# Weight column sums for a folded layer norm: one DVE reduction of the whole block, or column-tiled matmuls with a small DVE reduction behind them

**Profiler page.** One profiled execution on the slowest core, in us unless ns is written; L12 is line 12 of the kernel. 1 busy time (PEld: TensorE's weight loads), 2 busy tenths in 40 slices (PEclk: granted clock), 3 DMA queues, 4 the chain that ended last, 5 costly groups with the idle time before them and its releaser, 6 DMA issues.

```text
span 2681.5 us, 35882 instructions; the slowest of 8 cores (2671.5 to 2681.5 us)
## 1 busy us (share of the span) xinstructions
PE 2367.0 (88%) x13177; PEld 1103.1 (41%) x13177; DVE 1262.2 (47%) x1878; ACT 742.5 (28%) x804; POOL 102.8 (4%) x200
## 2 busy tenths in 40 slices
PE   6798898959997889888988999999994779999991
PEld 3343333323443444444444444444442444444440
DVE  1999999982235666665666651001015521000115
ACT  4100000000002667666766850000014520000023
POOL 2000000000000000000000000000000000000000
PEclk9899999979998999999999999999997989999996
DMA  9677777806970000000001213555338645444339
GB/s 151 120 129 127 129 126 128 144 16 126 177 138 0 1 1 1 1 1 1 1 2 25 41 33 64 88 90 90 64 63 171 120 77 92 80 67 67 67 100 308
DMA packets 35204, 216.20 MB, mean 81 GB/s; under 512 B 5472, under 2 KB 5472, under 8 KB 11616
## 3 DMA queue, kind: packets, MB, share of 16 engines
q0 software_dynamic: 27792, 177.19, 39.4%
q1 hardware_dynamic: 7248, 36.73, 4.3%
HBM read 365.89 MB, written 25.19 MB: 146 GB/s over the span
## 4 chain that ended last, share of the span: by engine, by line
PE 59%; DVE 20%; DVEq 7%; ACT 5%; issue 4%; DMA 4%; POOL 0%; ACTq 0%; another core or an unknown queue 0%; POOLq 0%; SPq 0%
PE ps L662 16%; PE ps L719 15%; DVE WSUM L759 9%; PE ps L535 7%; PE ps L503 6%; PE ps L590 5%; DVE BST L822 4%; ACT P L1165 4%; PE ps L568 2%; PE ps L488 2%; DVEq L758 1%; DMA XT<-XTO 1%; DMA XRA<-XOWN 1%; DVEq L927 1%; DVE VF L953 1%
## 5 line engine op out<-in xcount | busy, mean ns | idle before, releaser
L1165 ACT ACTIVATE P<-ps 128x1024 bf16<-128x1024 f32 (+1 forms) x576 | 524.9, 950 | 217.5 <-PE ps L535 206.1
L719 PE MATMUL ps<-W,Q 128*128 128x512 bf16 x2048 | 445.0, 379 | 0.0
L662 PE MATMUL ps<-W,Q 128*128 128x512 bf16 x2048 | 442.7, 379 | 0.0
L468 PE MATMUL ps<-XT,WQ 128*128 128x512 bf16 x1920 | 433.4, 388 | 1.8 <-DVE MROWN L776 0.8
L535 PE MATMUL ps<-Q,KF 128*128 128x512 bf16 (+15 forms) x1536 | 326.4, 315 | 73.9 <-ACT P L1165 26.0
L590 PE MATMUL ps<-P,VF 128*128 128x512 bf16 (+15 forms) x1536 | 325.6, 315 | 1.6 <-DVE VF L953 1.5
L662 PEld LDWEIGHTS ps<-W,Q 128*128 128x128 bf16 x2048 | 200.4, 98 | 241.6 <-issue 0.7
L719 PEld LDWEIGHTS ps<-W,Q 128*128 128x128 bf16 x2048 | 200.1, 98 | 240.9
L468 PEld LDWEIGHTS ps<-XT,WQ 128*128 128x128 bf16 x1920 | 189.3, 100 | 234.1 <-issue 21.1
L759 DVE TENSOR_REDUCE WSUM<-WQ 128x128 f32<-128x4096 bf16 x32 | 228.1, 7127 | 59.7 <-DMA WQ<-WQ 56.9
L928 DVE RECIPROCAL RZ<-ps 128x256 f32<-128x256 f32 x128 | 224.9, 1757 | 63.5 <-PE ps L603 57.5
(11 more groups left out here) (122 smaller groups left out, 1461.1 us busy)
## 6 DMA issues: line engine op xcount, KB each, us to landing
W<-WO POOLq DMA_DIRECT2D x32, 1024.0 KB, 10.7
W<-BW POOLq DMA_DIRECT2D x32, 1024.0 KB, 11.1
WQ<-WQ POOLq DMA_DIRECT2D x30, 1024.0 KB, 15.2
XS<-XB POOLq DMA_DIRECT2D x24, 1024.0 KB, 10.3
XR<-XTB POOLq DMA_DIRECT2D x24, 1024.0 KB, 12.5
OUT<-OST SPq DMA_DIRECT2D x16, 1024.0 KB, 7.6
XT<-XTO POOLq DMA_DIRECT2D x16, 512.0 KB, 34.4
X1D<-Y SPq DMA_DIRECT2D x8, 1024.0 KB, 8.1
```

What stands on the lines that cost most here:

```text
L468: mm = pe.matmul(bank(t, b0 + e), t.WQ[hd % 3][:, c * 128:(c + 1) * 128], t.XT[:, c * 1024 + e * 512:c * 1024 + (e + 1) * 512], start=(c = ...
L662: mm = pe.matmul(bank(t, half * 4 + tt), t.Q[:, q + tt * 128:q + (tt + 1) * 128], w[:, (c % 8) * 512:(c % 8 + 1) * 512], start=(c == 0), s ...
L719: mm = pe.matmul(bank(t, half * 4 + tt), t.Q[:, q + tt * 128:q + (tt + 1) * 128], w[:, (c % 8) * 512:(c % 8 + 1) * 512], start=(c == 0), s ...
L1165: s.activation(t.P[n % NPR][:, 0:wid], t.PS[j % 2][:, 0:wid], AF.Exp, scale=SCALE).then_inc(t.exp_rdy, 1)
```

**Old kernel.**

| what | value |
|---|---|
| time, median of 3 runs (lowest to highest) | 2683.06 us (2682.10 to 2683.46) |
| profiled execution: its own time | 2682.55 us |
| profiled execution: span of its slowest core | 2681.5 us |
| mean granted TensorE clock of the cores | 0.955 to 0.959 of full speed |
| busy in the span: TensorE, DVE, ScalarE | 2367.0, 1262.2, 742.5 us |
| heads 2 to 31 and the down projection's sums | about 95 to 600 us of the span |
| DVE's sum of a block (line 759) | 32 of 7127 ns for the query blocks |
| DVE's statistics of a tile (line 822) | 8 operations of 678 ns |
| a block of weights or tile of tokens, as loaded | 1024.0 KB in bf16 |

**Reference program.**

```python
q   = layernorm(x) @ Wq.T
lat = layernorm(x) @ [Wk_down; Wv_down].T        # 512 columns
k, v = k_cmp @ Wk_up.T, v_cmp @ Wv_up.T
x = x + layernorm(softmax(mask(q @ k.T * scale)) @ v @ Wo.T)
x = x + layernorm(moe_lora(layernorm(x)))        # base_W, 28 experts, top 2
# x: (2, 4096, 4096); 32 query heads, 8 key heads of 128
```

**Patch.** TensorE now adds the chunks of a block first. `chunk_sums` uses 32 columns of ones as the stationary operand, and streams the block as eight pieces of 512; pieces m and m + 4 go to the same 32 rows of a PSUM bank, so the four row groups hold partial sums. DVE adds four groups of 128 columns from PSUM, and `column_sum` multiplies by 1/32, since each group holds the same value in 32 rows. The sum over the partitions of a head now runs in the middle of the next head's matmuls. `chunk_sums` of a head waits until the queries of the head before it are evicted. The down blocks are loaded from head 25 on, where it was 28, and summed within heads 28 to 31; the first chunks of the own down projection are split by bank pairs.

```diff
+SUMS = list(range(28)) + [32, 28, 33, 29, 34, 30, 35, 31]
+SUM_NO = {k: n for n, k in enumerate(SUMS)}
...
         if hd >= 3:
-            g.wait_ge(t.qm_mm, hd - 2)
-            g.wait_ge(t.ws_rdy, hd - 2)
+            g.wait_ge(t.cw_mm, SUM_NO[hd - 3] + 1)
...
-        if 28 <= hd < 31:
+        if 25 <= hd < 28:
...
+    def chunk_sums(k, b):
+        w = t.WQ[k % 3] if k < 32 else t.WKV[k - 32]
+        for m in range(8):
+            grp = m % 4
+            mm = pe.matmul(bank(t, b)[grp * 32:(grp + 1) * 32, :], t.ONES[:, 0:32],
+                           w[:, m * 512:(m + 1) * 512], start=(m < 4), stop=(m >= 4))
+        mm.then_inc(t.cw_mm, 1)
...
-        mm.then_inc(t.qm_mm, 1)
-        column_sum(hd, bank(t, 6 + hd % 2)[:, 0:1])
+            if hd >= 29 and c == 7:
+                column_sum(32 + hd - 29, bank(t, 6 + hd % 2)[:, 1:2])
+            if c == 15:
+                column_sum(hd - 1, bank(t, 7 - hd % 2)[:, 0:1])
+            if hd >= 28 and c == 27:
+                pe.wait_ge(t.q_ev, hd)
+                pe.wait_ge(t.wkv_ld[hd - 28], 16)
+                chunk_sums(32 + hd - 28, 7 - hd % 2)
+        pe.wait_ge(t.q_ev, hd - 1)
+        chunk_sums(hd, 6 + hd % 2)
+    column_sum(35, bank(t, 6)[:, 1:2])
+    column_sum(31, bank(t, 7)[:, 0:1])
...
-        v.tensor_reduce(t.WSUM[:], src[:].rearrange("p (c f) -> p f c", c=32, f=128), axis=AX, op=AL.add)
+        v.tensor_reduce(t.WSUM[:], bank(t, b).rearrange("p (c f) -> p f c", c=4, f=128), axis=AX, op=AL.add)
...
+    for hd in range(3, 33):
+        weight_sums(hd - 1, 6 + (hd - 1) % 2)
+        n = hd - 4
         if 0 <= n < 24:
             tile_statistics(n)
         if n % 4 == 0 and 4 <= n <= 24:
             tile_factors(n // 4 - 1)
+        q_evict(hd - 1)
+        if 28 <= hd < 32:
+            weight_sums(32 + hd - 28, 7 - hd % 2)
```

More of the change, by code:

```diff
@@ L128, in tensors @@
     t.own_var, t.own_sd = S("own_var"), S("own_sd")
+    t.cw_mm = S("cw_mm")
     t.ws_rdy = S("ws_rdy")
@@ L333, in gpsimd_program @@
             g.dma_start(out=t.XS[n % 2][:], in_=t.XB[n]).then_inc(t.xs_ld[n % 2], 16)
-        if 28 <= hd < 31:
-            g.dma_start(out=t.WKV[hd - 28][:], in_=t.WKVD4[hd - 28]).then_inc(t.wkv_ld[hd - 28], 16)
-    g.wait_ge(t.qm_mm, 30)
-    g.wait_ge(t.ws_rdy, 30)
+        if 25 <= hd < 28:
+            g.dma_start(out=t.WKV[hd - 25][:], in_=t.WKVD4[hd - 25]).then_inc(t.wkv_ld[hd - 25], 16)
+    g.wait_ge(t.cw_mm, SUM_NO[29] + 1)
     g.dma_start(out=t.WKV[3][:], in_=t.WKVD4[3]).then_inc(t.wkv_ld[3], 16)
@@ L418, in tensor_program @@
     pe = nc.tensor
-    def column_sum(k, out):
[L422 to L425, removed]
+    def chunk_sums(k, b):
[5 more added lines that the diff above has]
+        mm.then_inc(t.cw_mm, 1)
+    def column_sum(k, out):
+        n = SUM_NO[k]
+        pe.wait_ge(t.ws_rdy, n + 1)
+        ws = t.WSH[:, (n % 2) * 256:(n % 2 + 1) * 256]
+        pe.matmul(out, ws[:, 0:128], t.B32[:, 0:1], start=True, stop=False)
+        pe.matmul(out, ws[:, 128:256], t.B32[:, 0:1], start=False, stop=True).then_inc(t.cs_mm, 1)
     def squares(c):
@@ L470, in tensor_program @@
                                start=(c == 0), stop=(c == 31))
[L471 to L474, removed]
-        mm.then_inc(t.qm_mm, 1)
-        column_sum(hd, bank(t, 6 + hd % 2)[:, 0:1])
+            if c == 31:
+                mm.then_inc(t.qm_mm, 1)
+            if hd == 2:
+                if c == 7:
+                    pe.wait_ge(t.var_rd, 1)
+                    chunk_sums(0, 6)
+                    chunk_sums(1, 7)
+                if c == 23:
+                    column_sum(0, bank(t, 6)[:, 0:1])
+                    column_sum(1, bank(t, 7)[:, 0:1])
+                continue
@@ L479, in tensor_program, with own_down @@
+    def own_down(c, e, cg):
+        mm = pe.matmul(bank(t, e * 4 + cg), t.WKV[cg][:, c * 128:(c + 1) * 128],
+                       t.XT[:, c * 1024 + e * 512:c * 1024 + (e + 1) * 512],
+                       start=(c == 0), stop=(c == 31))
+        if c == 31:
+            mm.then_inc(t.kv_mm, 1)
+        return mm
     pe.wait_ge(t.q_ev, 31)
-    for cg in range(4):
-        column_sum(32 + cg, bank(t, 6)[:, 1 + cg:2 + cg])
+    for c in range(8):
+        for e in range(2):
+            for cg in range(2):
+                own_down(c, e, cg)
@@ L482, in tensor_program @@
     pe.wait_ge(t.q_ev, 33)
-    for cg in range(4):
-        pe.wait_ge(t.wkv_ld[cg], 16)
-    for c in range(32):
+    for c in range(8):
+        for e in range(2):
+            for cg in range(2, 4):
+                mm = own_down(c, e, cg)
+        if c % 4 == 3:
+            mm.then_inc(t.xo_mm, 1)
+    for c in range(8, 32):
         for e in range(2):
             for cg in range(4):
[L488 to L492, removed]
+                mm = own_down(c, e, cg)
@@ L749, in vector_program, with weight_sums @@
     v.drain().then_inc(t.const_rdy, 1)
[L752 to L757, removed]
+    def weight_sums(k, b):
+        n = SUM_NO[k]
+        v.wait_ge(t.cw_mm, n + 1)
+        if n >= 2:
+            v.wait_ge(t.cs_mm, n - 1)
+        hi = t.WSH[:, (n % 2) * 256:(n % 2) * 256 + 128]
+        lo = t.WSH[:, (n % 2) * 256 + 128:(n % 2) * 256 + 256]
         v.drain()
-        v.tensor_reduce(t.WSUM[:], src[:].rearrange("p (c f) -> p f c", c=32, f=128), axis=AX, op=AL.add)
+        v.tensor_reduce(t.WSUM[:], bank(t, b).rearrange("p (c f) -> p f c", c=4, f=128), axis=AX, op=AL.add)
         v.drain()
@@ L763, in weight_sums @@
         v.tensor_tensor(lo, t.WSUM[:], hi, AL.subtract).then_inc(t.ws_rdy, 1)
[L765 to L771, removed]
     def own_statistics():
@@ L802, in q_evict @@
         v.wait_ge(t.qm_mm, hd + 1)
-        v.wait_ge(t.cs_mm, hd + 1)
+        v.wait_ge(t.cs_mm, SUM_NO[hd] + 1)
         ncs = t.NCS[:, hd:hd + 1]
@@ L806, in q_evict @@
         v.tensor_single_scalar(ncs, bank(t, 6 + hd % 2)[:, 0:1], -1.0, AL.mult)
+        if hd >= 28:
+            b = 7 - hd % 2
+            v.tensor_single_scalar(t.NCS[:, hd + 4:hd + 5], bank(t, b)[:, 1:2], -1.0, AL.mult)
         for e in range(2):
@@ L839, in tile_factors @@
         v.drain().then_inc(t.rm_rdy, 1)
-    wq_sums(0)
-    wq_sums(1)
     own_statistics()
[L844 to L854, removed]
+    weight_sums(0, 6)
+    weight_sums(1, 7)
+    q_evict(0)
+    q_evict(1)
+    for hd in range(3, 33):
+        weight_sums(hd - 1, 6 + (hd - 1) % 2)
+        n = hd - 4
         if 0 <= n < 24:
@@ L858, in vector_program @@
             tile_factors(n // 4 - 1)
[L859 to L867, removed]
+        q_evict(hd - 1)
+        if 28 <= hd < 32:
+            weight_sums(32 + hd - 28, 7 - hd % 2)
+    v.drain().then_inc(t.q_ev, 1)
     kcv = t.KCV[:].rearrange("p (s r q) -> p s r q", s=8, r=4, q=512)
```

**Forecast.** The prediction took DVE to bound the query heads, with loads the next limit. Waits -69, clock -14, one-column matmuls -6 and tiled matmuls +16 us summed to -73, or about 2610 us, range 2596 to 2634.

**After the run.** Change in run time: -2.6%.

| what | before | after |
|---|---|---|
| time, lowest to highest | 2682.10 to 2683.46 us | 2611.55 to 2613.54 us |
| ratio, 95% interval | | 0.9737 (0.9715 to 0.9759) |
| profiled execution: its own time, span of the slowest core | 2682.55, 2681.5 us | 2611.55, 2610.5 us |

The account below looks back on a forecast made before the run.

Parts of the forecast that it names:

- DVE sets the pace and gets slack: Query heads: DVE, not TensorE, sets the pace; its sum falls from 7.1 to about 0.9 us, needing some 10.5 us a head.
- All but 5 us of the waits go: TensorE's 74.1 us of waits for DVE's split sum, about 27 behind the last head, shrink to 5: -69 us.
- The clock comes back: Query matmuls: without pauses the clock stays high, 388 ns towards 379 over 1920 matmuls, 17 us, of which 14 taken.
- Half of the one-column matmuls' 11.6 us is saved: One-column matmuls cost 11.6 us; inside a running stream about half stays: -6 us.
- The tiled matmuls cost 0.43 us a block, 16 us: 36 added blocks of eight column-tiled matmuls, each further four costing 0.21 us, a block 0.43: +16 us.
- The loads just fit: Weight loads, the next limit, should just fit at 147 GB/s; third blocks in heads 25 to 27 may cost a few microseconds.
- The rival: Loads stay at 126 GB/s, tiles come late, heads stay near 16.5 us: about 2690 us; chance of slower 0.04.

**Why the prediction was right.**

The main cause of the 71 us is that DVE (VectorE) has less to do for each block of weights. Before, with its addition of 4096 elements, 7.1 us, DVE came round to the next head only every 16.5 us or so, while TensorE needs 13.9 for a head, and TensorE waited 74.1 us in all for the sums; after, 5.8 us. Two runs isolate this. With the addition cut to 512 elements and all else as before, and so with seven eighths of the sum left out, the kernel took 0.9699 of its time (0.9671 to 0.9728). With the full addition left to DVE, in the new order and with the new places of the loads, it took 0.9995 (0.9982 to 1.0007). The order alone gives nothing that can be measured; the shorter DVE work alone gives the whole gain.

The stage from head 2 to the down projection went from 514.2 to 448.3 us. A head without waits and without tiled matmuls takes 13.87 us in the run with the shortened sum, so 30 heads take 416.1 us. A head of the changed kernel takes 14.52 us, so its tiled matmuls cost 0.65 us a block. The rest divides as follows:

| part of the stage, us | before | after | change | predicted |
|---|---|---|---|---|
| 30 heads without waits, at full clock | 416.1 | 416.1 | 0 | |
| TensorE's wait for the split sums | 74.1 | 5.8 | -68.3 | -69 |
| tiled matmuls, 36 x 0.65 | 0 | 23.4 | +23.4 | +16 |
| what remains (slower clock, one-column matmuls, other) | 24.0 | 3.0 | -21.0 | -20 |
| stage | 514.2 | 448.3 | -65.9 | -73 |

In the run with the shortened sum the same stage took 435.0 us, 13.3 less than in the changed kernel; 23.4 us for tiled matmuls less 9 to 10 us of waits is about that.

- **DVE sets the pace and gets slack.** Right. The forecast was 10.5 us of DVE work a head; DVE is busy 43.79 of 65 us, 9.8 us of each 14.52 us head. The reduction from PSUM took 0.69 us where about 0.9 was forecast.
- **All but 5 us of the waits go.** Right: 5.8 us are left, 4.2 at head 2 and 1.6 behind the last head. (Behind the last head of the kernel before it was 26.1 us, not 27.) The tail needs the rearrangement for this: with the short sum in the old places, 8.1 us of waits stayed behind the last head.
- **The clock comes back.** Right in kind. Before, the granted clock averaged 0.95 in stretches such as 335 to 400 us, in which TensorE kept pausing about 2 us before the one-column matmuls; after, where it does not pause, it is 1.00, the 2.4 GHz level. The mean of the query matmuls fell from 388 to 381 ns, 13 us over 1920, against the 14 forecast. By the steps between starts it is 12: before, 72 steps were long, most of them 0.43 us (the 1.2 GHz level) where 0.216 is usual, and together they took 14.7 us more; after, 12 such steps took 2.5 us more. In the Trainium skill, the page "TensorE: Matmul & The Clock Gate" says in its Part 1 that an idle TensorE falls back to half rate and regains the full rate by being busy; the trace agrees in that the lower averages stand only in stretches with pauses (0.76 from 535 to 600 us before, with TensorE busy for 38.09 of 65 us).
- **Half of the one-column matmuls' 11.6 us is saved.** The size was nearly right, the working was not. The 11.6 us add up the 160 ns or so of each, but the two of a pair start 0.03 us apart. In an unbroken stream a pair takes 0.06 us, and behind a wait 0.24, as from 372.39 to 372.63 us in the kernel before:

```profile
372.39 0.16 PE L424 MATMUL ps<-ONES,WSH 128*128 128x1 bf16 x1 [2.10 <-DVE WSH L763]
...
372.63 11.56 PE L468 MATMUL ps<-XT,WQ 128*128 128x512 bf16 x45
```

  Over all 36 pairs that is 6.5 us before and 2.3 after, so 4 us were saved where 6 were forecast, because the waits went.
- **The tiled matmuls cost 0.43 us a block, 16 us.** The mis-sized term: about 0.65 us, 23.4 us. The forecast took the step between two passes out of attention's rows and left out the switch into the tiles and out, 0.22 us a block. With the pass done twice, a head grew by 0.43 us, which is the pure pass. The trace of the kernel before shows the whole price already, in the rows around the eight tiled matmuls at 944.02 us that the forecast used:

```profile
943.50 0.59 PE L590 MATMUL ps<-P,VF 128*128 128x512 bf16 x2
...
944.57 0.61 PE L535 MATMUL ps<-Q,KF 128*128 128x448 bf16 x4
```

  Two full matmuls at 0.216 us end their step at 943.93, and the next full one starts at 944.57: 0.64 us for eight tiled ones. In the Trainium skill, the same page says in Part 3, "Packing small matmuls", that outputs at different 32-partition slices of PSUM run concurrently, and measures 2.38 times for three tiles; here four tiles give 8 x 0.215 / 0.43 = 4.0 times between passes, and 8 x 0.215 / 0.65 = 2.6 times with the switch. (0.215 us is a full matmul's step, 67 us for 312.)
- **The loads just fit.** Right: 147 GB/s at a share of 0.91, and no wait of TensorE for weights. The heads with a third block, from 400 to 470 us, ran at 159 GB/s and 0.98, and cost nothing that can be seen. The rival, loads that stay at 126 GB/s and heads that stay at 16.5 us, fell with that.

That the sum of -73 came out at -71 is in part luck. The mechanism was right, but in the stage where the prediction put all of it only 66 us were saved, because the tiled matmuls cost 7 us more than forecast. Another 2.6 us came from the own down projection, whose matmuls no longer start behind a long pause. About 3 us more lie in the stages behind it, which the change does not touch; they differ by 10 us between the cores of a single run of either kernel, so these 3 us are within what chance gives.

**What to carry to other kernels.**

When one engine's total work in a loop is longer than the matmuls it serves, less work on that engine is what to look for, and some of it may cheaply go to the engine that was waiting; taking its results later bought nothing here. The sum over the chunks of a 128 x 4096 block cost TensorE about 0.65 us in four column tiles, and DVE 0.7, where DVE alone took 7.1 us. Price a short group of matmuls from the full matmul ahead of it to the full one behind it: the step inside the group, 0.43 us, left out a third of the price. After such a move, look at what runs full next: here TensorE, with the load queues close behind it.

**What the runs showed of the hardware.**

- DVE's strided addition did not have one price an element. 4096 bf16 elements of SBUF, read 128 elements apart, took 7.12 us and 512 took 1.03 us, so 1.70 ns for each further element; 512 f32 elements of PSUM in the same order took 0.69 us. The narrower type in SBUF was the slower one. In the Trainium skill, "VectorE: DVE Perf Modes" lists the reduction in its perf-mode tier table at the same single rate from bf16, f32 and PSUM; by these rows that rate alone does not give the time. Memory, type and step in bytes differ together here, so no run tells the cause.
- The share of the DMA engines did not scale with the rate. 126 GB/s at 0.74 to 0.79 would put the limit at 160 to 170; with the short sum in the old places the engines were at 1.00 to 1.02 of their time at 151 to 155 GB/s in the heads, while other loads, later in the kernel before, reached 175 at 0.98. Here the room read from a partly filled queue was more than there was.
